# A graph attention kernel: TensorE's order inside a slot turned round, first scores one tile ahead, both products of a transformed layer in one

## The chip, the cores and the metric

One core of a Trainium2 chip runs the whole program. The metric is the device time of one execution in microseconds (us). Times below come from the runs of the kernel before and from one profiled execution of it. The engines are called PE or TensorE (matmul; PEld is its weight load), DVE or VectorE, ACT or ScalarE, POOL or GpSimd, and SP, which only issues transfers here.

## The reference

Eight graphs (b), each of 1024 nodes with 128 features, and an adjacency matrix of zeros and ones go through two layers:

```python
h = jnp.maximum(_layernorm(x, axis=-1), 0.0)
x = x + _L0_gnn_ref(h, adj, a_0, a_1, a_2, a_3)   # scores = leaky_relu((h*a_0) @ h.T) where adj == 1
                                                  # alpha = softmax(scores); out = alpha @ h
h = jnp.maximum(_layernorm(x, axis=-1), 0.0)
x = x + _L1_gnn_ref(h, adj, W, a)                 # hW = h @ W; s1 = hW @ a1; s2 = hW @ a2
                                                  # e = leaky_relu(s1[:, None] + s2[None, :]), adj > 0
                                                  # att = softmax(e, axis=1); out = elu(att @ hW)
```

The softmax of the first layer runs along a row, that of the second down a column. A general path for other values of adj stands behind a flag and isn't entered with these inputs.

## The kernel before

The work is cut into 64 tiles of 128 rows (eight per graph, t or u is the tile in its graph), and a hand-written loop over 77 slots n places one tile n of the first layer and one tile v = n - 12 of the second layer into each slot. Each engine runs its own list in the order in which the loop writes it; semaphores hold an instruction until what it needs is there. There is no scheduler.

First layer, tile n. TensorE `scores` (lines 905 to 910: six matmuls of 512 columns for a product in split precision and two with the mask) into `ps_score`; ScalarE `relu0` (459); VectorE `top` (632: adds, and finds the row's maximum); GpSimd `below_top` (380: subtracts from the maximum); TensorE turns the tile (879, eight transposes into `ps_turn`); ScalarE `exp0` (450); TensorE `mix` (919, eight products with h into `ps_mix`); VectorE `add_mix` (640, 642, 645: reciprocal, scaled sum, statistics). Of tile n the turn, exp0, mix and add_mix stand in slot n + 1.

Second layer, tile v. ScalarE `relu1` (467), GpSimd `leaky1` (385), TensorE turns the mask (929, into `ps_mask`), VectorE `low` (653), ScalarE `exp1` (473), VectorE `scale_hw` (662, 664), TensorE `aggregate` (940, into `ps_agg`).

Once per graph, at fixed places of a graph's eight slots, come the steps between the layers. The layer norm of either layer is bn_stats, `spread` (586, 588) on VectorE, `inverse_deviation` (363, a power) on GpSimd, `shifts` (593) on VectorE and `normalise` on GpSimd (370, 373) and ScalarE (443), half the tiles each. Then h is turned for the first layer (`turn_h0`; ScalarE and VectorE split it in high and low parts, 435, 436, 575, 577), and for the second (h1); s1 is four matmuls with a wide constant (887), s2 eight matmuls of one column (981), and hW eight matmuls of 128 columns (887). GpSimd also makes each tile's mask (358), two tiles ahead. The out eviction of a graph (elu: 488, 686, 520, 742) stands in the slot of its last aggregation. One PSUM tile `ps_turn` serves every turn, in rounds: a round starts when the one before has been taken out.

TensorE's order in a slot of the kernel before is: turn of tile n - 1, scores of n, (turn h1, s1 or hW), mix of n - 1, (s2), (turn h0), mask turn of v + 1, aggregation of v. In slots 0 to 11 the second layer has no tile yet; that stretch is called the fill, slots 64 to 76 are the drain, and the 52 slots between are the steady part. A slot is named below by n mod 8.

## Time and profile before

| what | value |
|---|---|
| median of 3 runs | 618.46 us (617.22 to 618.75) |
| the profiled execution | 618.7 us, span 616.9 us |
| mean granted TensorE clock | 0.981 |
| TensorE busy | 515.5 us (84%), weight load 456.3 us (74%) |
| VectorE, GpSimd, ScalarE busy | 366.5, 357.0, 344.1 us (59, 58, 56%) |
| moved | 42.7 MB, mean 69 GB/s |

The span runs from the first to the last instruction; 1.8 us of the execution lie around it. A share of busy time mixes fill, steady part and drain, and a wait of an engine that is not the last to arrive costs nothing. Weight loads start one behind the other when TensorE has all it needs, so that the difference of two start times of weight loads gives the length of a step at full supply.

### The profile page before, as it was taken

To read this page: it belongs to the slowest core of one execution; us is meant where nothing else is said; L and a number is where in the kernel's file an instruction comes from. 1 tells how busy PE (TensorE), PEld (TensorE's weight loads), DVE (VectorE), ACT (ScalarE), POOL (GpSimd) and SP (SyncE) were. 2 spreads that over 40 slices of the span, in tenths; PEclk is the share of its full clock that TensorE was granted. 3 is DMA by queue.
4 is the path that set the end of the run, shared out by engine and by line. 5 is a ranking of instruction groups with operands and counts; after the bars stand their busy time and mean duration, and the time that the engine had idled before them with its cause. 6 is when DMAs were issued, how large, how long until landed. Compare 5 with 4: busy or idle time off the path is not lost. (4 is left out here: it accounts for less than half of the span.)

```text
span 616.9 us, 10681 instructions
## 1 busy us (share of the span) xinstructions
PE 515.5 (84%) x3948; PEld 456.3 (74%) x4005; DVE 366.5 (59%) x1126; ACT 344.1 (56%) x466; POOL 357.0 (58%) x308
## 2 busy tenths in 40 slices
PE   0676769889998899889998899889997999887582
PEld 0465657789887888878897888788887888786582
DVE  1334443466667585867657585867577574756643
ACT  2233433575666664675557565666467557465662
POOL 5126442886467664776477664776477664563470
PEclk9999898999999999999989999999999999999988
DMA  8121232113312231323212230323212210100101
GB/s 275 70 69 68 70 103 69 61 44 103 103 36 70 71 109 61 103 67 92 83 35 69 96 110 35 103 70 104 69 36 89 84 35 2 34 1 1 36 1 36
DMA packets 26919, 42.74 MB, mean 69 GB/s; under 512 B 2160, under 2 KB 18672, under 8 KB 26864
## 3 DMA queue, kind: packets, MB, share of 16 engines
q1 hardware_dynamic: 26864, 42.02, 21.2%
q8 instruction: 33, 0.54, 0.3%
q14 instruction: 22, 0.18, 0.1%
HBM read 37.82 MB, written 4.19 MB: 68 GB/s over the span
## 5 line engine op out<-in xcount | busy, mean ns | idle before, releaser
L385 POOL TENSOR_TENSOR n<-n,s_fifth 128x1024 f32<-128x1024 f32 x64 | 151.5, 2373 | 42.9 <-ACT n L467 42.9
L380 POOL TENSOR_SCALAR z<-z,top 128x1024 f32<-128x1024 f32 x64 | 71.6, 1119 | 169.3 <-DVE top L632 168.6
L940 PE MATMUL ps_agg<-hw_scaled,n 128*128 128x128 f32 x1024 | 132.3, 284 | 24.2 <-DVE hw_scaled L664 19.9
L450 ACT ACTIVATE prob_t<-ps_turn 128x1024 f32<-128x1024 f32 x64 | 65.8, 1027 | 153.9 <-PE ps_turn L879 153.9
L940 PEld LDWEIGHTS ps_agg<-hw_scaled,n 128*128 128x128 f32 x1024 | 122.8, 196 | 28.3 <-issue 15.6
L919 PEld LDWEIGHTS ps_mix<-h,prob_t 128*128 128x128 f32 x1024 | 123.9, 192 | 10.9 <-issue 3.6
L919 PE MATMUL ps_mix<-h,prob_t 128*128 128x129 f32 x1024 | 125.4, 275 | 1.1 <-ACT prob_t L450 1.1
L632 DVE CUSTOM_DVE_ANT_0 z<-ps_score,z 128x1024 f32<-128x1024 f32 x64 | 78.1, 1220 | 66.4 <-issue 65.9
L879 PE MATMUL ps_turn<-ident,z 128*128 128x128 f32 x512 | 69.6, 279 | 36.0 <-POOL z L380 23.9
L473 ACT ACTIVATE n<-n,low 128x1024 f32<-128x1024 f32 x64 | 73.5, 1149 | 45.5 <-DVE low L653 41.4
L879 PEld LDWEIGHTS ps_turn<-ident,z 128*128 128x128 f32 x512 | 56.6, 142 | 43.6 <-POOL z L380 39.3
L467 ACT ACTIVATE n<-s_fifth,s 128x1024 f32<-128x1024 f32 x64 | 72.3, 1141 | 22.8 <-DVE s L726 22.8
L653 DVE CUSTOM_DVE_ANT_0 n<-ps_mask,n 128x1024 f32<-128x1024 bf16 x64 | 78.1, 1220 | 1.8 <-issue 1.8
L459 ACT ACTIVATE z<-ps_score 128x1024 f32<-128x1024 f32 x64 | 64.4, 1006 | 18.3 <-PE ps_score L910 18.3
L358 POOL TENSOR_SCALAR no_edge<-adj_in 128x1024 bf16<-128x1024 int32 x64 | 66.8, 1044 | 5.4
L662 DVE RECIPROCAL rinv<-total 128x1 f32<-128x1 f32 x64 | 10.5, 164 | 90.7 <-ACT n L473 89.8
L905 PE MATMUL ps_score<-h_hi,ah_hi 128*128 128x512 f32 x128 | 57.5, 449 | 3.2 <-DVE ah_lo L577 3.2
L907 PE MATMUL ps_score<-h_hi,ah_lo 128*128 128x512 f32 x128 | 52.4, 409 | 0.0
L906 PE MATMUL ps_score<-h_lo,ah_hi 128*128 128x512 f32 x128 | 51.9, 405 | 0.0
L929 PE MATMUL ps_mask<-ident_bf,no_edge 128*128 128x128 bf16 x512 | 39.9, 222 | 8.2 <-DVE low L653 5.4
L929 PEld LDWEIGHTS ps_mask<-ident_bf,no_edge 128*128 128x128 bf16 x512 | 33.9, 99 | 9.9 <-DVE low L653 6.0
L363 POOL TENSOR_TENSOR rstd<-var_eps,halves 128x4 f32<-128x4 f32 (+1 forms) x24 | 29.5, 1228 | 7.3 <-DVE var_eps L588 5.8
(84 smaller groups left out, 593.8 us busy)
## 6 DMA issues: line engine op xcount, KB each, us to landing
adj_in<-in_adj_dram SPq DMA_DIRECT2D x64, 512.0 KB, 3.3
x_sb<-in_x_dram SPq DMA_DIRECT2D x8, 512.0 KB, 4.1
out_dram<-y SPq DMA_DIRECT2D x8, 512.0 KB, 3.4
a_rel<-in_L_gnn_a_dram SPq DMA_DIRECT2D x4, 0.5 KB, 5.7
w_sb<-in_L_gnn_W_dram SPq DMA_DIRECT2D x1, 64.0 KB, 7.2
a_pair<-in_L_gnn_a_dram SPq DMA_DIRECT2D x2, 0.5 KB, 6.7
```

The source lines that it names most:

```text
L358: pool.tensor_scalar(no_edge[b % 3][:, t, :], adj_in[m % ADJ_RING][:, :], -1.0, FAR, ALU.add, ALU.mult).then_inc(mask_ready, 1)
L380: pool.tensor_scalar(z[n % Z_RING][:, :], z[n % Z_RING][:, :], -1.0, top0[b % 2][:, t:t + 1], ALU.mult, ALU.add).then_inc(y0_ready, 1)
L385: pool.tensor_tensor(n1[v % N1_RING][:, :], n1[v % N1_RING][:, :], s1_fifth[:, :], ALU.add).then_inc(leaky1_ready, 1)
L450: nc.scalar.activation(prob_t[n % PT_RING][:, :], ps_turn[:, :], ACT.Exp, scale=-1.0).then_inc(prob_ready, 1)
L467: nc.scalar.activation(n1[v % N1_RING][:, :], s1_fifth[:, :], ACT.Relu, bias=s2_08[:, u:u + 1], scale=4.0).then_inc(relu1_ready, 1)
L473: nc.scalar.activation(n1[v % N1_RING][:, :], n1[v % N1_RING][:, :], ACT.Exp, scale=-1.0, bias=low1[b % 2][:, u:u + 1], accum_out=total1[b ...
L632: nc.vector.tensor_tensor_reduce(out=z[n % Z_RING][:, :], in0=ps_score[:, :], in1=z[n % Z_RING][:, :], scale=1.0, scalar=-3e38, op0=ALU.ad ...
L653: nc.vector.tensor_tensor_reduce(out=n1[v % N1_RING][:, :], in0=ps_mask[:, :], in1=n1[v % N1_RING][:, :], scale=-1.0, scalar=3e38, op0=ALU ...
L879: ins = nc.tensor.transpose(ps_turn[:, c * P:(c + 1) * P], source(c), ident[:, :])
L919: ins = nc.tensor.matmul(ps_mix[:, 0:D + 1], prob_t[n % PT_RING][:, c * P:(c + 1) * P], h[b % 2][:, c, :], start=(c == 0), stop=(c == T - 1))
L929: ins = nc.tensor.transpose(ps_mask[:, c * P:(c + 1) * P], no_edge[b % 3][:, c, u * P:(u + 1) * P], ident_bf[:, :])
L940: ins = nc.tensor.matmul(ps_agg[:, c * P:(c + 1) * P], n1[v % N1_RING][:, c * P:(c + 1) * P], hw_scaled[v % 4][:, :], start=(u == 0 and c ...
```

## The change

1. In the steady part TensorE's slot becomes scores of n, turn of n - 1, mask turn of v, aggregation of v - 1, (turn h1 or s1 or h0), mix of n - 1, (hW). The other engines' lists are reordered: VectorE begins a slot with `top` (before, `low` and the small steps of the layer norms came first), and the `spread` and `shifts` of both layers now stand behind `add_mix`. ScalarE begins with relu0, then exp0, relu1 one tile ahead, exp1. GpSimd begins with leaky1, and ends with below_top, as before.
2. In the fill (n up to 11) scores run one tile ahead, odd tiles into `ps_agg`, which has no other use yet; slot 0 makes two tiles. Masks are made three tiles ahead. At the start GpSimd normalises graph 0 before it makes the first masks.
3. W and the two vectors W·a are one tile `w_wide` of 130 columns, so hW and s2 come out of eight products of 130 columns, six of them in `ps_turn`, two in `ps_mix`. s1 is made by turning column 128 of hW, spread over 128 columns: eight transposes instead of four matmuls. The s2 matmuls are gone. hW is made two slots earlier than before and double buffered.
4. The steps of layer norm 0 and turn_h0 come one slot earlier. The first half of graph b's scores may start when the first half of turn_h0 is taken.

```diff
-STATS0_SLOTS, SPREAD0_SLOT, NORM0_SLOT, TURN0_SLOT = (-6, -5), -4, -3, -2
-SPREAD1_SLOTS, NORM1_SLOTS, TURN1_SLOT, S_SLOT, HW_SLOT = (5, 8), (6, 9), 10, 11, 12
+STATS0_SLOTS, SPREAD0_SLOT, NORM0_SLOT, TURN0_SLOT = (-7, -6), -5, -4, -3
+SPREAD1_SLOTS, NORM1_SLOTS, HW_SLOT, S_SLOT = (5, 8), (6, 9), 10, 11
...
+def score_tiles(n):
+
+    if n == 0:
+        return [0, 1]
+    m = n + 1 if n < FILL else n
+    return [] if n == FILL or m >= G else [m]
...
+        def scores_bank(m):
+
+            return ps_agg if m % 2 == 1 and m <= FILL else ps_score
...
@@ GpSimd
             inverse_deviation(0, slice(0, T), 1)
+            normalise(x_sb[0], h[0], 0, 1, 1)
             for m in range(MASK_AHEAD):
                 mask(m)
-            normalise(x_sb[0], h[0], 0, 1, 1)
             for n in range(SLOTS):
+                if 0 <= n - LAG < G:
+                    leaky1(n - LAG)
...
-                if n < G:
-                    below_top(n)
-                for v in relu1_tiles(n):
-                    leaky1(v)
+                for m in score_tiles(n):
+                    below_top(m)
...
@@ TensorE
+            def products_hw(b):
+
+                wait_taken(("hw", b))
+                for t in range(T):
+                    if t < HW_TURN:
+                        lo = t // 3 * BANK + t % 3 * HW_COLS
+                        out_ = ps_turn[:, lo:lo + HW_COLS]
+                    else:
+                        out_ = ps_mix[:, (t - HW_TURN + 1) * HW_COLS:(t - HW_TURN + 2) * HW_COLS]
+                    if t == HW_TURN:
+                        pe.wait_ge(x1_ready, min(HW_SLOT + T * b, G))
+                    ins = nc.tensor.matmul(out_, h1_t[:, t * P:(t + 1) * P], w_wide[:, :], start=True, stop=True)
...
+            def turn_s1(b):
+
+                pe.wait_ge(hw_tail_taken, b + 1)
+                pe.wait_ge(turn_taken, TAKEN["hw", b])
+                turn(("s1", b), lambda c: hw[b % 2][:, c, D:D + 1].to_broadcast([P, P]))
```

TensorE in a plain steady slot of the kernel before, from the mix of tile n - 1 on (L919 mix, L929 mask turn, L940 aggregation, L879 turn, L905 scores; in this one h of the next graph is turned too):

```order
L919 MATMUL ps_mix<-h,prob_t 128x129 [waits x1_ready,prob_ready]
L919 MATMUL ps_mix<-h,prob_t 128x129 x7
L879 MATMUL ps_turn<-ident,h 128x128 [waits turn_taken,h_act_ready0,h_pool_ready0]
L879 MATMUL ps_turn<-ident,h 128x128 x7
L929 MATMUL ps_mask<-ident_bf,no_edge 128x128 [waits w1_ready]
L929 MATMUL ps_mask<-ident_bf,no_edge 128x128 x7
L940 MATMUL ps_agg<-hw_scaled,n_2 128x128 [waits scaled_ready,att_ready]
L940 MATMUL ps_agg<-hw_scaled,n_2 128x128 x7
L879 MATMUL ps_turn<-ident,z 128x128 [waits turn_taken,y0_ready]
L879 MATMUL ps_turn<-ident,z 128x128 x7
L905 MATMUL ps_score<-h_hi,ah_hi 128x512 [waits z_ready]
```

And of the kernel changed, from the end of the scores of tile n (L928) to the mix of tile n - 1 (L904 turn, L949 mask turn, L960 aggregation, L941 mix):

```order
L928 MATMUL ps_score<-no_edge,ident_bf 128x512 [waits mask_ready]
L928 MATMUL ps_score<-no_edge,ident_bf 128x512
L904 MATMUL ps_turn<-ident,z 128x128 [waits prob_ready,y0_ready]
L904 MATMUL ps_turn<-ident,z 128x128 x7
L949 MATMUL ps_mask<-ident_bf,no_edge 128x128 [waits w1_ready]
L949 MATMUL ps_mask<-ident_bf,no_edge 128x128 x7
L960 MATMUL ps_agg<-hw_scaled,n_2 128x128 [waits scaled_ready,att_ready]
L960 MATMUL ps_agg<-hw_scaled,n_2 128x128 x7
L941 MATMUL ps_mix<-h,prob_t 128x129 [waits x1_ready,prob_ready,hw_tail_taken]
L941 MATMUL ps_mix<-h,prob_t 128x129 x7
```

The scores moved ahead of the turn, and the mix became the slot's last step, behind the mask turn and the aggregation.

VectorE in slot 6 of a graph in the kernel before, from the shifts of the second layer's norm (L593) to the add_mix (L640 to L645; L662 and L664 scale_hw, L632 top):

```order
L593 SCALAR_TENSOR_TENSOR shift<-mv,rstd 128x4 [waits rstd_ready1]
L662 RECIPROCAL rinv<-total_1 128x1 [waits agg_done,att_ready]
L664 TENSOR_SCALAR hw_scaled<-hw,rinv 128x128 [waits rinv1_ready]
L564 MEMSET gate_top 128x1 [waits relu0_ready]
L632 ISA z,top_0<-ps_score,z 128x1024
L632 ISA top_0 128x1
L640 RECIPROCAL rinv_0<-ps_mix 128x1 [waits mix_done]
L642 SCALAR_TENSOR_TENSOR x_2<-ps_mix,rinv_0,x_sb 128x128 [waits rinv0_ready]
L645 BN_STATS stats<-x_2 128x6 [waits x1_ready]
```

And the same slot of the kernel changed, from top (L641) to the shifts (L602; L662 low, L673 and L675 scale_hw, L649 to L654 add_mix):

```order
L641 ISA z,top_0<-ps_score,z 128x1024
L641 ISA top_0 128x1
L573 MEMSET gate_low 128x1 [waits leaky1_ready,mask_done]
L662 ISA n_2,low_1<-ps_mask,n_2 128x1024
L662 ISA low_1 128x1
L673 RECIPROCAL rinv<-total_1 128x1 [waits agg_done,att_ready]
L675 TENSOR_SCALAR hw_scaled<-hw,rinv 128x128 [waits rinv1_ready]
L649 RECIPROCAL rinv_0<-ps_mix 128x1 [waits mix_done]
L651 SCALAR_TENSOR_TENSOR x_2<-ps_mix,rinv_0,x_sb 128x128 [waits rinv0_ready]
L654 BN_STATS stats<-x_2 128x6 [waits x1_ready]
L602 SCALAR_TENSOR_TENSOR shift<-mv,rstd 128x4 [waits rstd_ready1]
```

The shifts stood ahead of top and of add_mix, and now stand behind both, so behind the wait for the slot's mix.

GpSimd in slot 6 of the kernel changed (L391 leaky1, L369 inverse deviation, L376 and L379 normalise, L364 mask, L386 below_top):

```order
L391 TENSOR_TENSOR n_2<-n_2,s_fifth 128x1024 [waits relu1_ready]
L369 TENSOR_TENSOR rstd<-var_eps,halves 128x4 [waits var_ready1]
L376 TENSOR_SCALAR h_l<-x_2,rstd,shift 128x128 [waits shift_ready1,turn_done]
L376 TENSOR_SCALAR h_l<-x_2,rstd,shift 128x128 x3
L379 TENSOR_SCALAR h_l<-h_l 128x512 [waits centred1]
L364 TENSOR_SCALAR no_edge<-adj_in 128x1024 [waits mask_done,adj_loaded1]
L386 TENSOR_SCALAR z<-z,top_0 128x1024 [waits z_ready]
```

Its order is that of before except for leaky1, which stood last; below_top still comes behind the normalisation and the mask.

## Rows read from the trace of the kernel before

**Rows 1.** The page's busy time, share of the span and instructions by engine.
```profile
PE 515.5 (84%) x3948; PEld 456.3 (74%) x4005; DVE 366.5 (59%) x1126; ACT 344.1 (56%) x466; POOL 357.0 (58%) x308
```

**Rows 2.** Waits from 104 to 540 us: total, times, longest.
```profile
POOL z L380 <- DVE top L632: 113.8, 40, 6.2
...
PEld ps_turn L879 <- POOL z L380: 19.9, 28, 1.6
...
PE ps_turn L879 <- DVE ah_lo L577: 8.6, 6, 1.4
```

**Rows 3.** Timeline, weight loads: the turns that open slots 12 and 64 (start, us).
```profile
108.25 0.86 PEld L879 LDWEIGHTS ps_turn<-ident,z 128*128 128x128 f32 x8
...
551.15 0.86 PEld L879 LDWEIGHTS ps_turn<-ident,z 128*128 128x128 f32 x8
```

**Rows 4.** Timeline, weight loads, 292.5 to 303.2 us: scores, h1, mix, turn, scores.
```profile
295.42 0.19 PEld L905 LDWEIGHTS ps_score<-h_hi,ah_hi 128*128 128x128 f32 x1
...
297.16 1.01 PEld L879 LDWEIGHTS ps_turn<-ident,h_l 128*128 128x128 f32 x8
298.14 1.86 PEld L919 LDWEIGHTS ps_mix<-h,prob_t 128*128 128x128 f32 x16
...
302.21 0.91 PEld L879 LDWEIGHTS ps_turn<-ident,z 128*128 128x128 f32 x8
303.08 0.19 PEld L905 LDWEIGHTS ps_score<-h_hi,ah_hi 128*128 128x128 f32 x1
```

**Rows 5.** Groups by line and shape (busy us, mean ns): s1 and s2 products.
```profile
L887 PE MATMUL ps_turn<-h_l_t,wa_fifth 128*128 128x512 f32 x32 | 15.0, 592 | 0.0
L981 PEld LDWEIGHTS ps_mask<-wa,h_l_t 128*128 128x128 f32 x128 | 15.0, 192 | 0.5 <-issue 0.5
```

**Rows 6.** Timeline of slot 4 of the fill, from its turn to the next.
```profile
41.62 0.86 PEld L879 LDWEIGHTS ps_turn<-ident,z 128*128 128x128 f32 x8 [2.01 <-POOL z L380]
...
42.75 1.03 ACT L450 ACTIVATE prob_t<-ps_turn 128x1024 f32<-128x1024 f32 x1 [3.68 <-PE ps_turn L879]
...
44.17 1.97 PEld L919 LDWEIGHTS ps_mix<-h,prob_t 128*128 128x128 f32 x16
...
44.59 1.02 ACT L459 ACTIVATE z<-ps_score 128x1024 f32<-128x1024 f32 x1 [0.81 <-PE ps_score L910]
...
46.98 1.12 POOL L380 TENSOR_SCALAR z<-z,top 128x1024 f32<-128x1024 f32 x1 [4.29 <-DVE top L632]
...
48.15 0.86 PEld L879 LDWEIGHTS ps_turn<-ident,z 128*128 128x128 f32 x8 [2.01 <-POOL z L380]
```

**Rows 7.** Groups by line and shape (busy us, mean ns): steps before a late turn.
```profile
L358 POOL TENSOR_SCALAR no_edge<-adj_in 128x1024 bf16<-128x1024 int32 x64 | 66.8, 1044 | 5.4
...
L642 DVE SCALAR_TENSOR_TENSOR x<-ps_mix,rinv,x_sb 128x128 f32<-128x128 f32 x64 | 22.5, 351 | 2.3
...
L645 DVE BATCH_NORM_STATS2 stats<-x 128x6 f32<-128x128 f32 x64 | 18.9, 295 | 2.2
...
L370 POOL TENSOR_SCALAR h_l<-x,rstd,shift 128x128 f32<-128x128 f32 x32 | 13.9, 448 | 3.0 <-DVE shift L593 3.0
L363 POOL TENSOR_TENSOR rstd<-var_eps,halves 128x8 f32<-128x8 f32 x8 | 13.2, 1650 | 6.1 <-DVE var_eps L588 5.3
...
L488 ACT ACTIVATE elu_exp<-ps_agg 128x512 f32<-128x512 f32 x16 | 8.7, 595 | 7.8 <-PE ps_agg L940 7.8
...
L373 POOL TENSOR_SCALAR h_l<-h_l 128x512 f32<-128x512 f32 x8 | 4.9, 612 | 0.7
```

**Rows 8.** Timeline of the start: the two masks ahead of graph 0's normalisation.
```profile
9.22 2.17 POOL L358 TENSOR_SCALAR no_edge<-adj_in 128x1024 bf16<-128x1024 int32 x2
```

**Rows 9.** Timeline, weight loads: TensorE's longest wait of the fill.
```profile
70.36 0.86 PEld L879 LDWEIGHTS ps_turn<-ident,z 128*128 128x128 f32 x8 [3.77 <-issue]
```

**Rows 10.** The windows view of the stretch behind that wait, with PEclk.
```profile
core 0: us, PE busy (x) PEld busy (x) DVE busy (x) ACT busy (x) POOL busy (x), PEclk, DMA share, GB/s
...
71.60:74.90 3.30, 3.30 (x11) 2.18 (x10) 0.00 (x0) 1.25 (x2) 0.00 (x0) 0.52 0.00 0
```

More of the change, by code:

```diff
@@ L133, in gat_kernel @@
         s2_08 = sb("s2_08", [P, T])
-        hw = sb("hw", [P, T, D])
+        hw = [sb(f"hw{i}", [P, T, HW_COLS]) for i in range(2)]
         n1 = [sb(f"n1_{i}", [P, N]) for i in range(N1_RING)]
@@ L148, in gat_kernel @@
         gate_dve = sb("gate_dve", [P, 1])
[L149 removed]
+        gate_top = [sb(f"gate_top{i}", [P, 1]) for i in range(2)]
+        gate_low = sb("gate_low", [P, 1])
         ps_score = ps("ps_score", [P, N])
@@ L481, in _ @@
                 v = n - LAG
-                elu = graph_at(n, ELU_SLOT)
+                elu, s_now = graph_at(n, ELU_SLOT), graph_at(n, S_SLOT)
+                if n <= FILL:
+                    if n >= 1:
+                        exp0(n - 1)
+                    for m in score_tiles(n):
+                        relu0(m)
+                else:
+                    for m in score_tiles(n):
+                        relu0(m)
+                    if n <= G:
+                        exp0(n - 1)
+                if n == 0:
+                    act.wait_ge(w_t_done, 1)
+                    nc.scalar.activation(w_t[:, :], ps_mix[:, 0:P], ACT.Copy).then_inc(w_t_ready, 1)
+                if 0 <= v + 1 < G and s_now is None:
+                    relu1(v + 1)
                 if elu is not None:
@@ L700, in _ @@
                     shifts(0, 0, T, b + 1)
-                for k, slot in enumerate(NORM1_SLOTS):
-                    b = graph_at(n, slot)
-                    if b is not None:
-                        shifts(1, k * HALF_T, (k + 1) * HALF_T, 2 * b + k + 1)
                 b = graph_at(n, CHECK0_SLOT)
@@ L881, in turn @@
                         ins.then_inc(turn_done, 1)
-            def products(what, left, right, width):
-                pe.wait_ge(turn_taken, 2 * ROUND[what])
-                for half in range(2):
-                    for c in range(half * BANK, (half + 1) * BANK, width):
-                        ins = nc.tensor.matmul(ps_turn[:, c:c + width], left(c), right(c), start=True, stop=True)
-                    ins.then_inc(turn_done, 1)
             def turn_h0(b):
@@ L948, in _ @@
                 v = n - LAG
-                if 1 <= n <= G:
-                    pe.wait_ge(y0_ready, n)
-                    turn(("y", n - 1), lambda c: z[(n - 1) % Z_RING][:, c * P:(c + 1) * P])
-                if n < G:
-                    scores(n)
+                if n <= FILL:
+                    if n >= 1:
+                        turn_y(n - 1)
+                    for m in score_tiles(n):
+                        scores(m)
+                else:
+                    for m in score_tiles(n):
+                        scores(m)
+                    if n <= G:
+                        turn_y(n - 1)
                 if n == 0:
```

304 lines of the change are left out of this document (152 added, 152 removed).

## The prediction, made before the changed kernel was run

> **What bounds the kernel now.** I read the page's busy shares first: TensorE is at 84%, the three others are below 60% [rows 1], so TensorE is the engine to ask about. Its share says nothing on whether it waits or is full, so the second view is the weight loads in order of time. From one score block to the next TensorE needs 303.08 - 295.42 = 7.66 us with all it wants at hand; 0.98 of that is the turn of h1, so a plain steady slot is **6.68 us** of TensorE work: scores 1.74, turn 0.87, mask turn, aggregation and mix the remaining 4.07 [rows 4]. The third view is the pair of turns that open slots 12 and 64: 551.15 - 108.25 = 442.9 us for 52 slots, 68.1 per graph of eight [rows 3]. Eight plain slots are 53.4, and the turns of h0 and h1 (0.9 and 0.98), s1 (15.0 / 8 = 1.9), s2 (1.9) [rows 5] and hW (about 1.9, eight products as in s2) are 7.6. So TensorE is full for 61 of 68.1 us, and 7.1 us per graph are waits. The waits view says on whom: the turn waits for GpSimd's below_top (19.9 us) and for the h0 split (8.6 us) [rows 2]. In the fill a slot takes 48.15 - 41.62 = 6.53 us, of which TensorE waits 2.01 for below_top [rows 6]: there the chain scores, relu0, top, below_top, turn is the bound.
>
> **The change part by part.** I add up three stretches, at full clock first, and then the clock.
>
> Start and fill. The two masks that stood ahead of the first normalisation (2.17 us) [rows 8] go behind it, so h0 is turned 2.1 us earlier; two tiles of scores then follow at the low clock of the start, and I place the first turn of a tile at 24.8 instead of 26.6, from which 61.7 us lead to slot 12. With scores a tile ahead a fill slot is turn 0.87 + scores 1.74 + mix 1.79 = 4.4 us, if nothing waits. The chain from scores to the ready tile is 46.98 + 1.12 - 42.49 = 5.6 us [rows 6], the scores starting 0.87 behind the turn, and has 8.8 us now until that tile's turn; exp0 starts 1.13 behind a turn's start and ends at 2.16 [rows 6], ahead of the mix at 2.6. ScalarE, VectorE and GpSimd have 2.1 to 2.3 us in such a slot. So seven slots of 4.4 (30.8); slot 1 6.2, as the clock is still low; slot 5 with h0 7.4, and 2.75 behind it for the h0 split, which is two engines' work in series; 1.75 in slot 8, where GpSimd comes late (below); slot 10 with h1 and hW 8.7; slot 11 4.1: 61.7 us. Slot 12 then starts at 24.8 + 61.7 = 86.5, not 108.25: **-21.7 us**. Bounds: -17, if each special slot costs 0.7 us more, and -25.
>
> Products. Per graph s1 falls from 1.9 to a turn (0.9), s2 goes, hW grows by 2 columns in 128, which is within 0.05 us. That takes 2.9 us per graph from TensorE. The turn of a column spread by a step of zero has no row; it is between a plain turn, 0.9, and the four matmuls it replaces, 1.9; I take 0.9, it is the same instruction. Over six graphs the other end is +6 us. TensorE's steady work is 52 x 6.68 + 6 x (0.9 + 0.98 + 0.9 + 1.9) = 375.4 us.
>
> Order, plain slots. Scores first leave 1.74 us more for below_top, and the mask turn and the aggregation (2.3 us) cover exp0. Relu0 may start 2.15 behind the start of the scores and below_top may end 5.66 behind it [rows 6]; the turn wants it at 6.68 + 1.74 = 8.4, so the wait of [rows 2] on below_top goes in plain slots. VectorE ends its add_mix 8.6 behind the slot's start and begins the next top at 9.9. Nothing is late; a plain slot is 6.68.
>
> Order, layer-norm slots. Here the new order costs. Slot 6: shifts now wait for add_mix, add_mix for the mix, and the mix is TensorE's last step. GpSimd stands in normalise until the shifts are there, and has mask and below_top queued behind it; TensorE meanwhile has only the scores of the next tile (1.74), then waits for that below_top. From the end of the mix: semaphore 0.3, scale_hw still in front on VectorE 0.65, add_mix 0.16 + 0.35 + 0.30 with gaps 0.88, shifts 0.2, normalise 4 x 0.45 + 0.61 = 2.4, mask 1.04 + 0.05, below_top 1.12 + 0.05, hand-over 0.1 [rows 6, 7]: 6.8, less 1.74: TensorE waits **5.05** in slot 7. Slot 4: the same with the norm of layer 0, no mask between, but the two elu evictions (2 x 0.6) [rows 7] sit in front of exp1 on ScalarE and hold scale_hw and so add_mix back by 1.2: 6.3 - 1.74 = **4.6** in slot 5. Slot 3: spread 0.85 (an estimate: one gate, eight aggregations and one sum, each among VectorE's shortest steps, bounded by 0.5 and 1.7), the power over eight columns 1.65 [rows 7], below_top 1.17, behind add_mix: 5.1 - 1.74 = **3.4** in slot 4. Two more remain or appear: the h0 split, 1.4 before [rows 2], **1.6**, as VectorE's half still comes behind scale_hw; and h1, which waits for exp0 behind ScalarE's four normalisations and then for its own two copies, about **1.75**, bounded by 0 and 2.5. In the steady part slot 6 comes seven times (the last without a mask, 4.0), slot 4 six times (the first without elu, 3.6), slot 3 five, h0 and h1 six times each: 34.3 + 26.6 + 17 + 9.6 + 10.5 = 98 us of waits, against 442.9 - 6.5 x 61 = 46 before. Steady part: 375.4 + 98 = 473.4, **+30.5 us**. Bounds: each of the three large waits is a chain of six rows, and I allow 0.7 to either side of each, +-13 us in all.
>
> Drain. Its chain low, exp1, scale_hw, one tile after the other, is written alike; I put it at **0**, +-3.
>
> Sum at full clock: 616.9 - 21.7 + 30.5 = 625.7 of span, with the 1.8 around it 627.5.
>
> Clock. TensorE's longest wait of the fill, 3.77 us, ended at 70.36; from 71.6 to 74.9 the granted clock is 0.52 of full, thus at the lower of its two levels, and steps before it have full-speed lengths [rows 9, 10]. The waits before slots 5 and 7 are longer than that one. Half speed over such a stretch costs 1.65 us; part of it may fall into the wait itself, so I take 1.3 for each of 13 waits of 4 us or more: **+17 us**. Bounds 0 and, if the slot 3 kind falls too and each stretch counts in full, 18 x 1.9 = +35. The Trainium skill, TensorE: Matmul & The Clock Gate, section on HAM oscillation, says that bursts which start behind a long enough idle gap start at the low clock again, each time; by that rule the cost comes once per such wait, and the row above agrees with it.
>
> **Forecast: 627.5 + 17 = 644.5, rounded to 645 us**; the profiled execution (618.7) lies 0.2 above the median (618.46), which I neglect. About 0.3%, 1.9 us, is what can be told from no change here.
>
> **Rivals.**
> (a) Clock stays up: 627.5, say 628. For it: most of the waits are shorter than 5 us, and the row is one case. Against: that case was shorter than the waits in question.
> (b) Deeper drops, two stretches for a wait or the 3.4 kind too: 628 + 35 = 663.
> (c) The other side, faster: the waits behind GpSimd are shorter than I make them. The place is the turn in slots 4, 5 and 7. They are 13 us per graph; with the clock up, the fill's 21.7 us are given back only if they are above 13 - 8.8 / 6 = 11.6. At 10 us, which is what is left when the scale_hw and elu delays vanish and each hand-over is 0.3 shorter, the kernel is at 628 - 18 = 610. For it: VectorE may pass scale_hw while the mix still runs. Against: each step of the chain has a row, and none can be left out.
> (d) TensorE gets full everywhere, as it is the busiest engine and loses 2.9 us of work per graph: 375 + 12 for the h0 split in the steady part, 56 less than now, with the fill 618.7 - 56 - 21.7 = 541. The wait for below_top is GpSimd's queue here, which speaks against it. The Trainium skill, Perfetto Trace Analysis, Identifying the Most-Contended Engine, tells the reader to optimise the busiest engine first; by that rule this is the result.
> (e) The change doesn't do what it says: the early scores bring nothing, since another engine holds the fill at 6.5 us a slot; 645 + 19 = 664. ScalarE, VectorE and GpSimd with at most 2.3 us per slot speak against it.
>
> **How the numbers follow.** Forecast 0.46, (a) 0.25, (b) 0.14, (c) 0.09, (d) 0.03, (e) 0.03. Slower by over 0.3% are the forecast, (a), (b), (e), 0.88, less 0.02 for a low end of (a); faster are (c) and (d), less 0.01: slower 0.86, same 0.03, faster 0.11. The range takes in (a) and most of (b) and (c): 612 to 668; outside are (d), half of (c) and the upper end of (b).
>
> **What would show each step.** In the changed profile: fill slots 4.4 us apart (step one); TensorE slots of 6.7 us from slot 0 to slot 2 of a graph; turns that wait 5, 4.6 and 3.4 us for below_top in slots 7, 5 and 4, and GpSimd's normalise idle before its first instruction, waiting for shifts; low clock behind these. If GpSimd's wait for shifts is small, the order part is wrong, and (c) or (d) holds; if the waits are there but the mean clock stays at 0.98 or more, (a).

## The result, and the profile of the changed kernel

| what | before | changed |
|---|---|---|
| median | 618.61 us (617.22 to 618.98, 4 runs) | 648.96 us (648.85 to 651.01, 4 runs) |
| ratio, 95% interval | | 1.0503 (1.0476 to 1.0529) |
| span of the profiled execution | 616.9 us | 647.2 us |
| mean granted TensorE clock | 0.981 | 0.940 |
| low-clock stretches, together | 5, 24.9 us | 19, 79.1 us |

Times and ratios below compare fast runs alone; only two runs count as slow, 611.45 and 611.53 us of the first kernel of experiment 9, whose fast ones are 600.88, 607.46 and 609.08.

The changed kernel is 5.0% slower, 4 us from the forecast of 645. The page of the changed kernel, busy time by engine:

```profile
PE 515.7 (80%) x3909; PEld 458.6 (71%) x3909; DVE 363.1 (56%) x1134; ACT 346.0 (53%) x466; POOL 362.1 (56%) x308
```

Against [rows 1] TensorE's busy time is unchanged (515.7 for 515.5), although the changed kernel gives it less to do. The busy time of matmuls at half clock is longer, so this row cannot show the saving. The span grew by 30.3 us, and the busy times of the three other engines moved by 5.1 us at most: the time is in waits.

Where it went is seen by cutting the span as the prediction cut it. Timeline of the changed kernel, weight loads: the first turn of a tile, the turns of slots 2 to 6, the scores that open slot 12, the turn that ends the steady part.

```profile
23.39 0.94 PEld L904 LDWEIGHTS ps_turn<-ident,z 128*128 128x128 f32 x8
27.93 0.91 PEld L904 LDWEIGHTS ps_turn<-ident,z 128*128 128x128 f32 x8
32.43 0.91 PEld L904 LDWEIGHTS ps_turn<-ident,z 128*128 128x128 f32 x8
36.93 0.91 PEld L904 LDWEIGHTS ps_turn<-ident,z 128*128 128x128 f32 x8
42.21 0.86 PEld L904 LDWEIGHTS ps_turn<-ident,z 128*128 128x128 f32 x8 [0.71 <-POOL z L386]
...
50.70 0.86 PEld L904 LDWEIGHTS ps_turn<-ident,z 128*128 128x128 f32 x8 [2.01 <-issue]
...
85.48 0.19 PEld L923 LDWEIGHTS ps_score<-h_hi,ah_hi 128*128 128x128 f32 x1
...
583.70 0.91 PEld L904 LDWEIGHTS ps_turn<-ident,z 128*128 128x128 f32 x8
```

| stretch | before [rows 3] | changed | difference | forecast |
|---|---|---|---|---|
| start and fill | 108.25 | 85.48 | -22.8 | -21.7 |
| steady part | 442.9 | 498.2 | +55.3 | +30.5 and +17 for the clock |
| drain | 65.8 | 63.5 | -2.3 | 0 |

Fill slots in which nothing waits stand 4.50 us apart, for 6.53 in [rows 6]. So one part of the change does what it was forecast to do, and the steady part takes it back more than twice. The next view is the waits of the changed kernel from 85 to 585 us, lines that name the turn.

```profile
PEld ps_turn L904 <- POOL z L386: 82.0, 18, 6.4
...
PE ps_turn L904 <- DVE ah_lo L586: 1.6, 6, 0.4
...
PEld ps_turn L976 <- ACT h_l_t L435: 3.9, 6, 0.7
```

In [rows 2] the same pair, turn behind below_top, stood at 19.9 us in 28 waits (of a window 64 us shorter); now it is 82.0 us in 18, all of them at three places of a graph. One graph of the changed kernel, timeline of the weight loads; the turn of h1 in slot 2 and the turn of hW for s1 in slot 3 come first, then the turns that open slots 4, 5, 6, 7, 0 and 1:

```profile
381.79 0.86 PEld L904 LDWEIGHTS ps_turn<-ident,h_l 128*128 128x128 f32 x8 [1.41 <-issue]
...
391.93 0.90 PEld L904 LDWEIGHTS ps_turn<-ident,hw 128*128 128x128 f32 x8
399.45 1.57 PEld L904 LDWEIGHTS ps_turn<-ident,z 128*128 128x128 f32 x8 [3.25 <-POOL z L386]
413.07 1.56 PEld L904 LDWEIGHTS ps_turn<-ident,z 128*128 128x128 f32 x8 [5.51 <-POOL z L386]
...
422.74 0.86 PEld L904 LDWEIGHTS ps_turn<-ident,z 128*128 128x128 f32 x8 [0.67 <-issue]
433.93 1.57 PEld L904 LDWEIGHTS ps_turn<-ident,z 128*128 128x128 f32 x8 [4.68 <-POOL z L386]
441.99 1.01 PEld L904 LDWEIGHTS ps_turn<-ident,z 128*128 128x128 f32 x8
448.78 1.01 PEld L904 LDWEIGHTS ps_turn<-ident,z 128*128 128x128 f32 x8
```

The three waits are 3.25, 5.51 and 4.68 us, and repeat from the third graph on. Read too the length of the turn itself: 1.56 or 1.57 behind each of them, 0.86 to 1.01 elsewhere. From 441.99 to 448.78 a plain slot is 6.79 us; the slot behind the wait of slot 7 (433.93 to 441.99) is 8.06. The windows view says why, first of a stretch well behind a wait, then of the one right behind the wait of slot 7 (the last three numbers are PEclk, DMA share and GB/s):

```profile
417.50:420.50 3.00, 3.00 (x31) 3.00 (x29) 1.99 (x3) 2.91 (x6) 2.52 (x2) 1.00 0.50 173
434.00:438.00 4.00, 4.00 (x27) 3.94 (x28) 1.20 (x3) 2.06 (x2) 3.81 (x3) 0.63 0.28 105
```

Behind the wait the granted clock is partly at the lower of its two levels: 0.63 in the mean for 4 us. 17 of the 18 waits have such a stretch at their end or behind it; 15 of these are 3.4 us long, two 6.8.

The chain that ends the wait of slot 5, timeline of the changed kernel from the scale_hw of slot 4 to the below_top that the turn at 413.07 waits for:

```profile
406.97 0.29 DVE L675 TENSOR_SCALAR hw_scaled<-hw,rinv 128x128 f32<-128x128 f32 x1
407.17 0.16 DVE L649 RECIPROCAL rinv<-ps_mix 128x1 f32<-128x1 f32 x1
407.37 0.35 DVE L651 SCALAR_TENSOR_TENSOR x<-ps_mix,rinv,x_sb 128x128 f32<-128x128 f32 x1
407.75 0.29 DVE L654 BATCH_NORM_STATS2 stats<-x 128x6 f32<-128x128 f32 x1
407.96 0.15 DVE L602 SCALAR_TENSOR_TENSOR shift<-mv,rstd 128x8 f32<-128x8 f32 x1
...
408.30 1.76 POOL L376 TENSOR_SCALAR h<-x_sb,rstd,shift 128x128 f32<-128x128 f32 x4 [5.45 <-DVE shift L602]
...
410.14 0.61 POOL L379 TENSOR_SCALAR h<-h 128x512 f32<-128x512 f32 x1
...
410.86 2.16 POOL L386 TENSOR_SCALAR z<-z,top 128x1024 f32<-128x1024 f32 x1
410.89 1.23 DVE L762 SCALAR_TENSOR_TENSOR y<-elu_sum,elu_exp 128x1024 f32<-128x1024 f32 x1 [2.10 <-ACT elu_exp L532]
```

The shifts stand behind add_mix and scale_hw, GpSimd is idle for 5.45 us at the head of normalise, and below_top comes after that. One row is new: below_top takes 2.16 us here, while y runs on VectorE, against 1.12 in [rows 6].

The first wait of this kind is the longest of all, 6.41 us, and y has no part in it:

```profile
89.13 2.36 POOL L391 TENSOR_TENSOR n<-n,s_fifth 128x1024 f32<-128x1024 f32 x1
...
94.21 0.16 DVE L673 RECIPROCAL rinv<-total 128x1 f32<-128x1 f32 x1 [1.31 <-ACT n L477]
...
94.61 0.16 DVE L649 RECIPROCAL rinv<-ps_mix 128x1 f32<-128x1 f32 x1
...
99.45 1.57 PEld L904 LDWEIGHTS ps_turn<-ident,z 128*128 128x128 f32 x8 [6.41 <-POOL z L386]
```

The weight loads of the mix end at 91.50, but add_mix starts at 94.61: it stands behind scale_hw, which waits for exp1, that for low, and low for GpSimd's leaky1, which ends at 91.49.

### The profile page after: what moved, and what is told of

It is laid out like the page before. It is cut to its first block, busy times and chain, and to the rows that moved or that the text cites. A ratio compares the mean times of both kernels' runs of the same rounds, so it can differ in the third digit from the quotient of the medians.

```text
span 647.2 us, 10490 instructions
## 1 busy us (share of the span) xinstructions
PE 515.7 (80%) x3909; PEld 458.6 (71%) x3909; DVE 363.1 (56%) x1134; ACT 346.0 (53%) x466; POOL 362.1 (56%) x308
## 4 chain that ended last, share of the span: by engine, by line
issue 34%; DVE 22%; POOL 19%; PE 13%; ACT 11%; DMA 1%; DVEq 0%; ACTq 0%; POOLq 0%
DVE hw_scaled L675 6%; POOL n L391 6%; ACT n L477 6%; POOL z L386 4%; PE ps_agg L960 4%; PE ps_turn L904 4%; DVE x L651 3%; DVE stats L654 2%; POOL h L376 2%; POOL h_l L376 2%; POOL rstd L369 2%; PE ps_mix L941 2%; DVE ah_lo L586 2%; POOL no_edge L364 2%; ACT h_l L449 2%
## 5 line engine op out<-in xcount | busy, mean ns | idle before, releaser
L391 POOL TENSOR_TENSOR n<-n,s_fifth 128x1024 f32<-128x1024 f32 x64 | 151.6, 2369 | 22.9 <-ACT n L471 22.9
L904 PE MATMUL ps_turn<-ident,z 128*128 128x128 f32 x512 | 82.6, 314 | 79.2 <-POOL z L386 75.6
L960 PE MATMUL ps_agg<-hw_scaled,n 128*128 128x128 f32 x1024 | 136.6, 289 | 7.6 <-DVE hw_scaled L675 7.6
L904 PEld LDWEIGHTS ps_turn<-ident,z 128*128 128x128 f32 x512 | 69.7, 163 | 96.9 <-POOL z L386 84.8
L960 PEld LDWEIGHTS ps_agg<-hw_scaled,n 128*128 128x128 f32 x1024 | 128.3, 203 | 9.3 <-ACT n L477 6.3
L941 PE MATMUL ps_mix<-h,prob_t 128*128 128x129 f32 x1024 | 125.0, 274 | 0.8 <-issue 0.8
L941 PEld LDWEIGHTS ps_mix<-h,prob_t 128*128 128x128 f32 x1024 | 120.2, 191 | 2.0 <-issue 0.9
L386 POOL TENSOR_SCALAR z<-z,top 128x1024 f32<-128x1024 f32 x64 | 76.9, 1202 | 73.1 <-DVE top L641 69.5
L662 DVE CUSTOM_DVE_ANT_0 n<-ps_mask,n 128x1024 f32<-128x1024 bf16 x64 | 78.1, 1220 | 62.3 <-POOL n L391 61.6
L641 DVE CUSTOM_DVE_ANT_0 z<-ps_score,z 128x1024 f32<-128x1024 f32 x58 | 70.8, 1220 | 65.0 <-issue 65.0
L369 POOL TENSOR_TENSOR rstd<-var_eps,halves 128x4 f32<-128x4 f32 (+1 forms) x24 | 29.5, 1227 | 104.7 <-DVE var_eps L597 104.7
L364 POOL TENSOR_SCALAR no_edge<-adj_in 128x1024 bf16<-128x1024 int32 x64 | 66.8, 1044 | 5.4
L675 DVE TENSOR_SCALAR hw_scaled<-hw,rinv 128x128 f32<-128x128 f32 x64 | 51.8, 809 | 2.2
L923 PE MATMUL ps_score<-h_hi,ah_hi 128*128 128x512 f32 x116 | 51.0, 440 | 1.9 <-DVE ah_lo L586 1.9
L949 PE MATMUL ps_mask<-ident_bf,no_edge 128*128 128x128 bf16 x512 | 47.2, 246 | 3.4 <-DVE low L662 3.4
L673 DVE RECIPROCAL rinv<-total 128x1 f32<-128x1 f32 x64 | 10.5, 164 | 66.2 <-ACT n L477 66.1
L925 PE MATMUL ps_score<-h_hi,ah_lo 128*128 128x512 f32 x116 | 46.4, 400 | 0.0
L924 PE MATMUL ps_score<-h_lo,ah_hi 128*128 128x512 f32 x116 | 45.9, 395 | 0.0
```

The lines of the kernel that those rows point to most:

```text
L364: pool.tensor_scalar(no_edge[b % 3][:, t, :], adj_in[m % ADJ_RING][:, :], -1.0, FAR, ALU.add, ALU.mult).then_inc(mask_ready, 1)
L386: pool.tensor_scalar(z[m % Z_RING][:, :], z[m % Z_RING][:, :], -1.0, top0[b % 2][:, t:t + 1], ALU.mult, ALU.add).then_inc(y0_ready, 1)
L391: pool.tensor_tensor(n1[v % N1_RING][:, :], n1[v % N1_RING][:, :], s1_fifth[:, :], ALU.add).then_inc(leaky1_ready, 1)
L641: nc.vector.tensor_tensor_reduce(out=z[m % Z_RING][:, :], in0=scores_bank(m)[:, :], in1=z[m % Z_RING][:, :], scale=1.0, scalar=-3e38, op0= ...
L662: nc.vector.tensor_tensor_reduce(out=n1[v % N1_RING][:, :], in0=ps_mask[:, :], in1=n1[v % N1_RING][:, :], scale=-1.0, scalar=3e38, op0=ALU ...
L675: nc.vector.tensor_scalar(hw_scaled[v % 4][:, :], hw[b % 2][:, u, 0:D], rinv1[:, v % 2:v % 2 + 1], None, ALU.mult).then_inc(scaled_ready, 1)
```

## The experiments

Line numbers in the diffs are left out; a + or - is against the changed kernel unless the text says otherwise. The kernel before had medians of 618.27 us (7 runs) beside the first four, and 617.46 (7 runs, two times) beside the others.

The theory: the late spread and shifts are the cause, through GpSimd's queue. The rivals: the low clock, the order of TensorE, the products.

**1. The steps of the norms back at the head of VectorE's slot**, and taken out behind add_mix.

```diff
                 elu = graph_at(n, ELU_SLOT)
+                b = graph_at(n, SPREAD0_SLOT)
+                if b:
+                    spread(0, 0, T, T * (b + 1))
+                b = graph_at(n, NORM0_SLOT)
+                if b:
+                    shifts(0, 0, T, b + 1)
+                for k, slot in enumerate(NORM1_SLOTS):
+                    b = graph_at(n, slot)
+                    if b is not None:
+                        shifts(1, k * HALF_T, (k + 1) * HALF_T, 2 * b + k + 1)
                 for m in score_tiles(n):
                     top(m)
...
```

> The changed kernel with one move on VectorE: spread of layer 0 and the shifts of both layers stand at the head of the slot again, ahead of top, and no longer behind add_mix. Theory A (the queue: GpSimd stands behind shifts or spread, these behind add_mix, that behind the slot's last TensorE step): the turns in slots 4, 5 and 7 of a graph no longer wait 3.2, 5.5 and 4.7 us, the low clock behind them goes too, and per graph 13.4 us of waits and about 5 us of clock leave 78.5; total 649 - 6.2 x 18 = about 540 us. Rival B (the turns wait because scores, relu0, top and below_top form too long a chain in the new order): the waits stay, 630 to 650 us.

Measured: 569.16 us (568.11 to 569.58), ratio 0.9205 (0.918 to 0.923). So 80 us hang on where three small VectorE steps stand in a list. Waits of this kernel from 90 to 500 us:

```profile
PEld ps_turn L904 <- issue: 24.6, 6, 4.5
PE ps_turn L904 <- DVE ah_lo L586: 21.8, 6, 4.0
```

The wait for below_top is down to 1.3 us in two waits, but the sum was 29 us short of what the theory asked for: the turn behind the split of h0 now waits 4 us once per graph, where it waited 0.7 us behind the 5.5 us wait of slot 5. That the larger waits had covered this one is the likely reading; experiment 8 shows that the place of the split decides it. The cause is shown, its size was put too high.

**2. Only the shifts of the second norm early.**

```diff
                 elu = graph_at(n, ELU_SLOT)
+                for k, slot in enumerate(NORM1_SLOTS):
+                    b = graph_at(n, slot)
+                    if b is not None:
+                        shifts(1, k * HALF_T, (k + 1) * HALF_T, 2 * b + k + 1)
                 for m in score_tiles(n):
```

> The changed kernel with only the shifts of layer 1's norm moved to the head of the slot. Theory A: the wait of the turn in slot 7 (4.7 us) goes with its stretch of low clock (about 1.7), those in slots 4 and 5 stay: 649 - 7 x 6.4 = about 605 us. If the three waits are one delay that is handed on, the loss comes back in the other slots and the time stays above 635. Rival B: no change.

Measured: 608.44 us, ratio 0.9843 (0.9811 to 0.9874), 40.5 below the changed kernel, where 569.16 is 79.8 below. This is near the 605 of the theory. The waits of slot 7 alone shrink, to 1.0 us each, and those of slots 4 and 5 stay (56.5 us in 18 waits for 78.1 in 17, from 90 to 560 us). The three waits add up, as the prediction had them.

**3. The fill without its early scores.**

```diff
-FILL = LAG - 1
+FILL = 1
```

> The changed kernel with FILL = 1 in place of 11: scores run a tile ahead in slot 0 only, and slots 2 to 11 have scores, turn, mix in the steady order with one bank. My account of the fill: its slots return from 4.5 to about 6.5 us, 9 or 10 of them, so 649 + 18 to 20 = about 668 us. Rival: the 22.8 us won before slot 12 come from the start (masks behind the normalisation) and the later special slots: no more than +5 us.

Measured: 676.39 us, ratio 1.0942 (1.0902 to 1.0982). The early scores are worth 27.4 us, more than the 18 to 20 that were expected; experiment 7 says why. Two weight loads of the fill of this kernel, a slot of 10.4 us between them:

```profile
65.03 1.01 PEld L904 LDWEIGHTS ps_turn<-ident,z 128*128 128x128 f32 x8
75.45 0.86 PEld L904 LDWEIGHTS ps_turn<-ident,z 128*128 128x128 f32 x8 [4.62 <-POOL z L386]
```

**4. The clock by itself.** TensorE turns masks that nobody reads while it would wait in slots 4, 5 and 7 (48 extra transposes each, the result unchanged).

```diff
+                    if n < G and n % T in (4, 5, 7):
+                        after(pe, w1_ready, v)
+                        for c in range(6 * T):
+                            nc.tensor.transpose(ps_mask[:, c % T * P:(c % T + 1) * P],
+                                                no_edge[v // T % 3][:, c % T, v % T * P:(v % T + 1) * P],
+                                                ident_bf[:, :])
```

> The changed kernel with 48 extra mask transposes (six times those of the slot, about 3.2 us at full clock, result overwritten) ahead of the waiting turns in slots 4, 5 and 7: the waits become work of no use, of the same or smaller length, so that only the clock differs. If the low clock costs 1.3 us or more for each of 18 waits: stretches at half clock in the steady part go, 649 - 23 to 30 = 619 to 626 us. Rival: the low clock falls on time in which other engines are the bound, 645 to 650 us. Should the clock fall all the same, idle TensorE is not what lowers it.

Measured: 638.43 us, ratio 1.0328 (1.0289 to 1.0366), clock 0.987, 3 low stretches of 18.3 us in all. The time lies between the two theories, and the graphs tell why. Turns of h1 of the first and the seventh graph, in the changed kernel and then in this one:

```profile
75.49 0.85 PEld L904 LDWEIGHTS ps_turn<-ident,h_l 128*128 128x128 f32 x8 [2.27 <-issue]
...
538.79 0.86 PEld L904 LDWEIGHTS ps_turn<-ident,h_l 128*128 128x128 f32 x8 [1.41 <-issue]
```

```profile
76.10 0.86 PEld L904 LDWEIGHTS ps_turn<-ident,h_l 128*128 128x128 f32 x8 [2.26 <-issue]
523.44 0.86 PEld L904 LDWEIGHTS ps_turn<-ident,h_l 128*128 128x128 f32 x8 [1.40 <-issue]
...
540.79 0.31 PEld L904 LDWEIGHTS ps_turn<-ident,z 128*128 128x128 f32 x3
```

463.3 us became 447.3: six graphs give 16.0 back, with 15 low stretches fewer (two of the changed kernel's were 6.8 us long), so about **1.0 us for each** in the mean. Waits of 1.7 to 2.5 us are left, and one low stretch. Then the last graph gives part of it back, where no norm is computed, slots 4 and 5 have no wait, and the extra transposes cost 2.8 and 2.7 us (530.29 to 540.79 is 10.5 us, where the changed kernel has 7.7). The clock is the smaller part: by this rate some 17 of the 55 us.

**5. The kernel before, with its spread and shifts put behind add_mix** (the reverse of 1, in the old order of TensorE). Against the kernel before:

```diff
-                b = graph_at(n, SPREAD0_SLOT)
-                if b:
-                    spread(0, 0, T, T * (b + 1))
-                b = graph_at(n, NORM0_SLOT)
-                if b:
-                    shifts(0, 0, T, b + 1)
-                for k, slot in enumerate(NORM1_SLOTS):
-                    b = graph_at(n, slot)
-                    if b is not None:
-                        shifts(1, k * HALF_T, (k + 1) * HALF_T, 2 * b + k + 1)
...
                     add_mix(n - 1)
...
+                for k, slot in enumerate(NORM1_SLOTS):
+                    b = graph_at(n, slot)
+                    if b is not None:
+                        shifts(1, k * HALF_T, (k + 1) * HALF_T, 2 * b + k + 1)
+                b = graph_at(n, SPREAD0_SLOT)
+                if b:
+                    spread(0, 0, T, T * (b + 1))
...
```

> The kernel before, with TensorE's order and all else as it was, but on VectorE the spread of layer 0 and the shifts of both layers moved from the head of the slot to behind add_mix. Theory A says that the move costs by its place behind the mix and before below_top; in the old order the mix of a slot ends early (it stands before mask turn and aggregation), so shifts come only about 1 us behind top: two of three turns wait 2 to 3 us more (normalise 2.4 and mask 1.1 ahead of below_top), 618 + 15 to 30 = 633 to 648 us. Rival (the old order has room for it, and only both changes together cost): within 5 us of 618.

Measured: 692.04 us (689.17 to 696.02), ratio 1.1214 (1.1158 to 1.1271). The direction is right, the size is not: +75 us, where at most 31 were expected. Waits from 104 to 560 us:

```profile
DVE rinv L662 <- ACT n L473: 128.9, 34, 6.5
...
PEld ps_turn L879 <- POOL z L380: 64.2, 30, 3.9
```

The waits of the turn rose from 19.9 us to 64.2, some 44 us in the wider window, more than was expected. Of the other 30 the clock has a part, 22 low stretches for 5 (0.926 in the mean for 0.981), some 17 us if each costs the 1.0 us of experiment 4, an estimate. The rest has no row of its own; scale_hw's wait for exp1, whose longest is 6.5 us here, stands in front of the late steps in VectorE's list. With 1 this makes a square: late steps cost 74.6 us in the old order and 79.8 in the new one. All the rest of the change together is worth 617.5 - 569.2 = 48 us of gain with early steps, and 692.0 - 649.0 = 43 with late ones.

**6. Below_top ahead of the norm steps on GpSimd**, the shifts left late.

```diff
                     leaky1(n - LAG)
+                for m in score_tiles(n):
+                    below_top(m)
...
-                for m in score_tiles(n):
-                    below_top(m)
```

> The changed kernel with VectorE as it is (spread and shifts behind add_mix), but on GpSimd below_top stands right behind leaky1, ahead of inverse deviation, normalise and mask. Theory A: what costs is that below_top is queued behind them, so this cures it from the other side: the waits in slots 4, 5 and 7 go, 560 to 585 us; a little above the 569 of the kernel with early norms where h0 or h1 come late for their turn. Rival (late shifts themselves cost, by late h0 and h1): above 610 us.

Measured: 642.2 us (641.7 to 642.36), ratio 1.0404 (1.0382 to 1.0427). A miss for the theory, and what its rival expected (above 610 us): the wait for below_top is gone (1.5 us in 6 waits, from 90 to 560 us), and 6.8 us are all that came of it. Timeline of this kernel, the turn of h1 of one graph, then slots 4 and 5:

```profile
302.44 0.86 PEld L904 LDWEIGHTS ps_turn<-ident,h_l 128*128 128x128 f32 x8 [3.20 <-issue]
...
329.02 2.35 POOL L391 TENSOR_TENSOR n<-n,s_fifth 128x1024 f32<-128x1024 f32 x1
329.17 3.28 DVE L762 SCALAR_TENSOR_TENSOR y<-elu_sum,elu_exp 128x1024 f32<-128x1024 f32 x1 [2.09 <-ACT elu_exp L532]
...
331.01 1.57 PEld L904 LDWEIGHTS ps_turn<-ident,h 128*128 128x128 f32 x8 [2.85 <-issue]
...
336.05 2.37 POOL L391 TENSOR_TENSOR n<-n,s_fifth 128x1024 f32<-128x1024 f32 x1
336.27 2.23 DVE L675 TENSOR_SCALAR hw_scaled<-hw,rinv 128x128 f32<-128x128 f32 x1
...
338.42 0.68 DVE L584 TENSOR_TENSOR h_lo<-ps_turn,h_hi 128x512 fp32r<-128x512 f32 x1
...
341.13 1.57 PEld L904 LDWEIGHTS ps_turn<-ident,z 128*128 128x128 f32 x8 [4.35 <-issue]
```

TensorE now waits for late h1 and h0, as the rival said: 3.20 us before the turn of h1, where the changed kernel had 1.41, and 2.85 before that of h0, where it had none. A third wait comes from elsewhere. The small scaling of 128 columns takes 2.23 us for 0.29, and ends when leaky1 ends (336.05 + 2.37 = 338.42). The split of h0 is queued behind it, and TensorE's next turn behind the split, 4.35 us late. y, next to another leaky1, takes 3.28 for 1.23. Over the whole kernel hw_scaled takes 1070 ns in the mean:

```profile
L675 DVE TENSOR_SCALAR hw_scaled<-hw,rinv 128x128 f32<-128x128 f32 x64 | 68.5, 1070 | 2.2
```

That gave a new theory, P: VectorE and GpSimd hold each other up, and it costs where a chain runs through it. Experiments 9 to 11 test it.

**7. The norm steps early as in 1, and no early scores in the fill as in 3.**

```diff
-FILL = LAG - 1
+FILL = 1
...
                 elu = graph_at(n, ELU_SLOT)
+                b = graph_at(n, SPREAD0_SLOT)
+                if b:
+                    spread(0, 0, T, T * (b + 1))
...
```

> The kernel with early norms (569 us) and FILL = 1: early scores in slot 0 only. It shares out the 49 us between that kernel and the one before. If the fill brings the same 20 to 28 us as it does in the changed kernel: 589 to 597 us, and TensorE's order with the smaller products is worth the remaining 21 to 29 us.

Measured: 581.17 us, ratio 0.9417 (0.9391 to 0.9442). That is below the 589 to 597 of the case that was worked out: the fill is worth 12 us here and 27 in 3. New order, products and doubled buffers alone are worth 617.5 - 581.2 = 36 us. The same kernel's turn of h1 in the first graph starts at 82.07, not at 98.77 as in 3, and neither has scores ahead: in a fill without early scores the late steps cost 16.7 us, and the worths of 27.4 and 12.0 differ by 15.4. Without them a plain fill slot of this kernel takes 5.91 us (turns at 35.67 and 41.58), not the 6.5 that experiment 3 expected.

**8. As 1, with the split of h0 ahead of the second layer's work** (before exp1 on ScalarE, before scale_hw on VectorE).

```diff
@@ VectorE, and likewise ScalarE with exp1
+                b = graph_at(n, TURN0_SLOT)
+                if b:
+                    turned_h0(b)
                 if 0 <= v < G:
                     scale_hw(v)
-                b = graph_at(n, TURN0_SLOT)
-                if b:
-                    turned_h0(b)
```

> The kernel with early norms (569 us), and in the slot of turn_h0 ScalarE splits h0 ahead of exp1 and VectorE ahead of scale_hw. There the next turn waits 4.0 us per graph for VectorE's half of the split. If ScalarE's place behind exp1 is the cause: the wait falls by 1 to 2.5 us with its stretch of low clock, six to seven times, 569 - 8 to 20 = 549 to 561 us. Rival: exp1 and with it the aggregation come late instead, no gain or up to 5 us lost.

Measured: **551.06 us** (550.57 to 551.34), ratio 0.8931 (0.8911 to 0.895). This is the fastest version, 10.7% below the kernel before and 15% below the changed one. Its page:

```profile
PE 482.4 (88%) x3853; PEld 434.8 (79%) x3909; DVE 381.7 (70%) x1134; ACT 342.6 (62%) x466; POOL 358.8 (65%) x308
```

The expectation (549 to 561) is met, and the wait of the next turn is down from 4.5 to 2.0 us. TensorE does the same work as in the changed kernel with 33 us less busy time: the clock is up (0.985), though 56 matmul records are missing here and explain some of it.

**9, 10, 11. hw_scaled by ScalarE**, behind exp1, in the kernels of 6 and 8 and in the changed kernel.

```diff
@@ ScalarE
                     exp1(v)
+                    scale_hw(v)
...
+                nc.scalar.activation(hw_scaled[v % 4][:, :], hw[b % 2][:, u, 0:D], ACT.Copy,
+                                     scale=rinv1[:, v % 2:v % 2 + 1]).then_inc(scaled_ready, 1)
@@ VectorE keeps the reciprocal
-                nc.vector.tensor_scalar(hw_scaled[v % 4][:, :], hw[b % 2][:, u, 0:D], rinv1[:, v % 2:v % 2 + 1],
-                                        None, ALU.mult).then_inc(scaled_ready, 1)
```

> The kernel with below_top first on GpSimd (642 us) plus one edit: hw_scaled is made by ScalarE behind exp1 instead of by VectorE. Its trace showed hw_scaled at 1070 ns in the mean (0.29 alone, 1.9 to 2.3 us where GpSimd's leaky1 runs at the same time, ending when leaky1 ends) and one y of 3.28 us. Theory P (the miss came from VectorE and GpSimd holding each other up over hw_scaled, with the h0 split, add_mix and the next top queued behind it): 5 to 8 us per graph come off in slots 5, 7 and 0, so 600 to 618 us, and the y of 3.3 us stays. Rival L (the late shifts alone cost this much, whatever hw_scaled takes): 635 to 645 us.

> The fastest kernel so far (551 us: norm steps early, h0 split ahead) plus hw_scaled on ScalarE. Its hw_scaled takes 728 ns in the mean on VectorE, with the h0 split in front of it already. Theory P: some of it lies on the path of add_mix and the next top, so 541 to 549 us. Rival: TensorE is nearly full there, the collisions are covered, and ScalarE now waits for VectorE's reciprocal in every slot: 550 to 558 us.

> The changed kernel (649 us) with hw_scaled on ScalarE. There hw_scaled meets leaky1 too (809 ns in the mean), but in slots 5, 7, 0, 1, 2; in slots 3, 4 and 6, whose ends carry the three waits, it takes 0.29 us. Theory P says that the place decides: the three chains lose only the 0.2 to 0.3 us of the short one, 18 times, less a new wait of ScalarE: 643 to 650 us. If the collisions cost wherever they stand, 0.5 us for each of 64 tiles comes off: 615 to 625 us.

Measured: 607.46 us (600.88 to 609.08) for the first (ratio 0.989, 0.9864 to 0.9916; the two medians alone give 0.984); 554.1 (0.8977, 0.8961 to 0.8993) for the second, 645.83 (1.0457, 1.0439 to 1.0474) for the third. In the kernel of 6 the one edit is worth 35 us; in the fastest kernel it loses 3, in the changed kernel it gives 3. Groups of the first of the three:

```profile
L488 ACT ACTIVATE hw_scaled<-hw,rinv 128x128 f32<-128x128 f32 x64 | 25.7, 402 | 18.9 <-DVE rinv L682 18.4 <-PE ps_agg L966 0.6
...
L768 DVE SCALAR_TENSOR_TENSOR y<-elu_sum,elu_exp 128x1024 f32<-128x1024 f32 x8 | 20.0, 2502 | 11.4 <-ACT elu_exp L543 11.3
```

The instruction takes 402 ns on ScalarE next to the same leaky1, and y stays slow at 2502 ns. So of the three expectations of P the first (600 to 618) and the third (643 to 650) hold, and the second (541 to 549) is a miss, where its rival (550 to 558) held: collisions are real, and cost only where they lie on a chain that TensorE waits for. In the changed kernel hw_scaled is slow in the slots that have slack, and takes 0.29 us in slots 4 and 6, whose chains end the waits. Below_top first is worth 645.8 - 607.5 = 38 us without this collision and 7 with it. The first kernel is still above 1 by 38 us; TensorE waits there 2.5 us for the turn of h0 and 3.7 or 5.3 us for the turn behind the split in a graph, where 1 has one wait of 4.5. How much of the 38 is y, how much the late shifts, and why the times of this kernel scatter from 600.88 to 609.08, was not tried.

## Why the prediction came out as it did

**Fill: the sum and the plain slots right, other terms off both ways.** -22.8 for -21.7, and slots of 4.50 us for 4.4. The first turn starts at 23.39 for 24.8, and slot 1 takes 4.54 us for 6.2: the clock was up by then (that turn takes 0.94 us, and 1.57 in the kernel before). Slot 5 with the h0 split takes 8.49 us (42.21 to 50.70) for 7.4 + 2.75. On the other side slot 4 takes 5.28 for 4.4, as below_top came 0.71 us late, slot 10 takes 9.87 for 8.7 and slot 11 4.87 for 4.1. From the first turn to slot 12 it is 62.1 for 61.7, and that it is so near is luck. The worth of the early scores alone was not a term of the prediction's sum, except in rival (e), at 19 us; experiments 3 and 7 say 27 and 12, depending on what else is late.

**Products: right where they can be read.** The turn of the spread column steps 0.9 us (391.93, 0.90), the value taken and not the other end of 1.9. The four extra steps of a graph (turns of h1, hW and h0, hW products) come to 4.35 us by the same timeline, for 4.68, 2.0 us less over six graphs. What wasn't in the sum: the hW products wait 0.65 us per graph for ScalarE's copy of h1 (3.9 us in the waits above).

**Plain slots: a little short.** 6.79 us for 6.68, the turn taking 0.98 for 0.87; over 52 slots 5.7 us.

**The three waits: right in place and cause, slot 5 mis-sized.** Slot 4: 3.25 for 3.4. Slot 7: 4.68 for 5.05; the shifts of slot 6 end 1.3 us behind the mix (427.64, where the next scores start, to 428.90), for 2.0 in the sum, as scale_hw was nearly out of the way. Slot 5: 5.51 for 4.6; most of the 0.9 is below_top's second microsecond next to y, for which the sum took the 1.12 of a row where the two did not meet. The prediction's 6.3 for this chain doesn't follow from the terms that it names either (6.8, less 1.1 for the mask, and 1.2 for elu, are 6.9), and elu held the shifts back by 0.9, not 1.2 (405.95 to 408.11 is 2.2 us). The first slot 5, without elu, was put at 3.6 and is 6.41: the sum had 0.65 us for scale_hw in front of add_mix, and it waited 3 us for leaky1, low and exp1. Together the three kinds are 82.0 us for 77.9, in 18 waits as counted. GpSimd's idle time at the head of normalise, which the prediction named as the sign, is the 5.45 us in the chain shown above. Experiment 1 shows the cause, 2 that the terms add.

**h0 and h1: too high.** h1 1.41 for 1.75. h0 0.67 for 1.6: this term was mis-sized, since the mix and the next scores now stand between the turn of h0 and the next turn, and cover most of the split. Both together were 7.6 us too much over six graphs. That the h0 wait is 4 us once the larger waits are gone (experiment 1) was not foreseen.

**Clock: the product right by luck, its two factors not.** The forecast was 13 waits of 1.3 us, 17 us. There were 17 stretches, as the 3.25 us kind falls too, all but once, and each is worth about 1.0 us of the end (16.0 us for 15 in experiment 4), so again some 17. In the slot behind a wait the cost is 8.06 - 6.79 = 1.27, the 1.3 of the prediction; that the rest comes back because TensorE's delay is partly taken out of its next wait is argued, and no run shows it. The Trainium skill, TensorE: Matmul & The Clock Gate, HAM oscillation, has one return to the low clock for each long enough gap; 17 of the 18 waits here agree with it.

**Sum of the steady part.** 498.2 less 17 is 481.2 at full clock, so the forecast of 473.4 was 7.8 too low. The terms above give 5.7 + 4.1 + 3.9 - 7.6 - 2.0 = 4.1 of it; 3.7 is unassigned. **Drain:** -2.3 us, inside its +-3. So the 4 us between 645 and 649 are less than some of the single terms were off by, and these errors partly cancel; what the prediction had right by its mechanism is the queue, the three places of its waits, and the low clock behind them.

**The rivals.** (a), the clock stays up, is refuted by 0.940. (b), 663: its count was nearly right (17 stretches of its 18), its 1.9 us for each was not. (c) needed these waits at 11.6 us per graph or less; they are 13.4. (d), full TensorE, 541: the changed kernel shows nothing of it, but experiment 8 is at 551, so the rule of the Trainium skill, Perfetto Trace Analysis, Identifying the Most-Contended Engine, to work for the busiest engine first, points at what the same order can give once no queue holds TensorE up. (e) is refuted by the fill slots of 4.50 us and by experiment 3.

What the prediction did not ask is what the same kernel would be with the steps left in front. Its own sum puts 77.9 us of waits and 17 of clock behind those steps; experiment 1 gave back 80 us.

## What to carry to other kernels

Read an in-order engine's list as a chain: when a step is moved behind a wait, add up everything queued behind it, on that engine and on those which it feeds, since three steps of 0.15 to 0.9 us here cost 80 us of 649. Remove the first wait that ends last, then look again, because a smaller one stands behind it (h0 behind below_top). Before pricing a VectorE step by its mean, look for GpSimd rows at the same time: next to one, 0.29 us can be 2.23, and this decides only where a chain runs through it.
